# Another order of the work within an attention step of a token-mixer, attention and expert layer

## The chip, the cores and the metric

One core of a Trainium2 chip runs the whole program. The time is the device time of one execution in microseconds (us). The engines are TensorE (PE, with its weight loads PEld), VectorE (DVE), ScalarE (ACT), GpSimd (POOL) and SyncE (SP), which issues transfers.

## The reference

The layer works on 64 sequences of 256 tokens with 256 channels, in float32.

```python
h = _L0_tok_ref(log_dt, inv_A_real, A_imag, B_ri, x, 256)       # a long convolution kernel per channel
h = h + attn(_layernorm(h))
h = h + ffn(_layernorm(h))

# attn: 16 heads of width 16, causal
Q, K = rope(proj(Wq, bq)), rope(proj(Wk, bk))                   # only the real half is kept
scores = where(causal, einsum('bhqd,bhkd->bhqk', Q, K) / sqrt(16), -1e10)
att = softmax(scores, axis=-1)
y = einsum('bhqk,bhkd->bhqd', att, V);  return y @ Wo.T + bo

# ffn: 8 experts, the two best of each token, a capacity per expert in order of tokens
k_probs, k_idx = top_k(softmax(xf @ router_w.T), 2)             # then normalised to sum 1
rank = (cumsum(one_hot(flat_e)) - 1)[flat_e];  keep = rank < capacity
out = silu(buf @ w1) @ w2                                       # summed back with k_probs, plus x
```

## The kernel before

The program is three parts, one after the other: `token_mixer`, `attention_and_routing` and `expert_mlps`. The change lies in the second. It handles one sequence of 256 tokens in a step, as two tiles of 128, and a step holds work of four sequences at once: for sequence p the second half of attention, for p+1 the scores and their row maxima, for p+3 the first layer norm and the projections, for p-1 the routing. The function `stages(i, p)` says which of these a step has (`s3`, `s2`, `s1` and `r`). `pipeline` runs seven steps, a loop with four steps in its body, and five more, 68 in all.

Each engine has its own `step(i, p)`, a list of instructions in an order written out by hand, and semaphores tie the lists together. An engine takes its list strictly in order; a wait in it holds all that follows.

The maxima. TensorE fills the two banks of `psm` in turn with scores of p+1, twelve times a step (`scores(k)`, L1043 and L1047, `k` from 0 to 11). Before fill k it waits that VectorE has reduced fill k-2 (`m_red`). VectorE's `maxima(k)` (L861) does that. `some(ks)` stands on both engines for a list of k. After the twelfth, TensorE turns the maxima (L1148), VectorE splits them into three bfloat16 parts (`msplit`, L917 to L920, the last signals `nT_ready`). SyncE writes them to memory (L537) and, when that has landed, loads them as three more rows under the queries of the next step's `q_st` (L542). That step's first matmul waits for this (`max_in`).

The exponentials. TensorE computes transposed scores of p with the maxima already in them (`scores_t(k)`, L993 and L998, `k` from 0 to 5) into the two halves of `pse`; ScalarE takes the exponential (`exps(k)`, L602); TensorE multiplies with the values (`weigh(half, a)`, L1015 and L1017) into `psb`; ScalarE copies that (`weighted`, L587); TensorE turns it (`turn_sums(half)`, L1028) into `psa`; VectorE divides by the sums (`divide(half)`, L848 to L852); when both halves are there, TensorE turns y (`transposes`, L971), it is split in a high and a low part (L590, L45) and projected (`project_tokens`, L1068).

The routing of p-1. TensorE turns the normalised rows, forms the logits (`by_token`, L1076) in `psa`; VectorE copies them (L886) and picks the two best (`choose()`, L777 to L809), with a few maxima in between; TensorE counts (`counts()`, L1083 to L1087); VectorE reads the ranks (`locate()`, L815, L817) and later works out slots (`place()`). In `choose()` and its neighbours, `note` counts an instruction, `fence` waits for all counted ones, `link` does both.

The projections of p+3. VectorE normalises (L765), TensorE turns the rows (L971), and after the high and low parts projects queries (L1059), values (L1068) and keys (L1059). VectorE multiplies by the rotation (`rotate`, L871). GpSimd splits queries and keys in three bfloat16 parts, SyncE writes them (L553) and loads them into the stacks with twelve transfers (L570).

SyncE's step is, in this order: the load of the next input rows `x` (L531), the maxima out (L537) and in (L542), the token rows (L548), the split parts out (L553), the stacks in (L570), the base rows out (L576). `psa` is shared by the turned rows, the logits, the turned sums and the ranks, one after the other.

The lines that set the order of TensorE around the maxima, at the end of its step:

```python
some((10, 11))
if s3:
    pe.wait_ge(y_ready, 2 * n)
    transposes(psb, y, yT_pe)
if s2:
    pe.wait_ge(m_red, 12 * num(i, p, 1))
    nc.tensor.transpose(psm[0:J * NH, 1, 0:P], nmax[:].rearrange("q j g s -> q (j g s)"), ident[:]).then_inc(nT_pe, 1)
```

Of the kernel before, what the change touches and what calls it, by code (L numbers as in the profile page):

```python
# [9 lines left out]
ALU = mybir.AluOpType  # L10
# [297 lines left out]
def attention_and_routing(nc, h0, rows, slots, out, parts, maxes, w_qk, w_v, w_o, router, b_qk, b_v, b_o, rope,  # L308
# [21 lines left out]
    with ExitStack() as ctx:  # L330
# [253 lines left out]
        def _(act):  # L584
# [8 lines left out]
            def step(i, p):  # L593
# [21 lines left out]
                if s3:  # L615
                    exps(2)
                    exps(3)
                    weighted(0)
                    exps(4)
# [3 lines left out]
                if s3:  # L623
                    exps(5)
                    weighted(1)
                    act.wait_ge(yT_pe, n)
                    copy_high(yT, psb, yT_high)
# [85 lines left out]
        def _(dve):  # L713
# [11 lines left out]
            def step(i, p):  # L725
# [46 lines left out]
                def choose():  # L772
# [27 lines left out]
                    some((4,))  # L800
# [3 lines left out]
                    some((5,))  # L804
                    fence()
                    link(v.tensor_tensor(rt[:, 1], rt[:, 1], cst[:, 0], ALU.mult))
                    link(v.tensor_reduce(tie[:, 1], rt[:, 1], AX.X, ALU.max))
# [73 lines left out]
                some((0, 1, 2, 3))  # L881
                if s1:
                    dve.wait_ge(x_in[m], 16 * pairs(i, p, 3))
                if r:
                    dve.wait_ge(lg_pe, n)
                    v.tensor_copy(lg[:].rearrange("q j e -> q (j e)"), psa[:, 0:J * E]).then_inc(lg_ready, 1)  # L886
                    choose()
                else:
                    if s1:
                        moments(x0[:, m], 0, var1)  # L890
                    some((4, 5))
                if s3:
                    divide(0)
                some((6, 7))
                if s1:
                    dve.wait_ge(rstd1, n3)

                    if not first(i, p, 2):
                        dve.wait_ge(xT_pe, num(i, p, 2))
                    normalise(xn, x0[:, m], 0, xn_ready)  # L900
                if r:
                    locate()
                some((8, 9))
                if s3:
                    divide(1)
                some((10, 11))
                if s3:
                    dve.wait_ge(yT_high, num(i, p))
                    low(v, yT[:, 1].rearrange("q a t -> q (a t)"), psb[:], yT[:, 0].rearrange("q a t -> q (a t)"))\
                        .then_inc(yT_ready, 1)  # L910
                if s2:
# [8 lines left out]
                    v.tensor_tensor(msplit[:, 2], mrest[:], msplit[:, 1], ALU.subtract).then_inc(nT_ready, 1)  # L920
                if s1:
# [39 lines left out]
        def _(pe):  # L961
# [13 lines left out]
            def step(i, p):  # L975
# [133 lines left out]
                if s3:  # L1109
                    if not first(i, p, -1):  # L1110

                        pe.wait_ge(h1_ready, num(i, p, -1))
                    weigh(0, 0)
                if r:
                    pe.wait_ge(x2T_ready, num(i, p, -1))
                    by_token(psa, x2T, wr, lg_pe)
                if s3:
                    scores_t(3)
                    weigh(0, 1)
                some((4, 5))  # L1120
                if s3:
                    scores_t(4)
# [3 lines left out]
                some((6, 7))  # L1126
                if s3:
                    scores_t(5)

                    weigh(1, 0)  # L1130
                    weigh(1, 1)

                    pe.wait_ge(y_ready, 2 * (n - 1) + 1)
                if r:
                    counts()
                some((8, 9))
                if s3:
                    if r:
                        pe.wait_ge(rank_read, num(i, p, -1))
                    turn_sums(1)  # L1140
                some((10, 11))
                if s3:
                    pe.wait_ge(y_ready, 2 * n)
                    transposes(psb, y, yT_pe)
                if s2:
# [3 lines left out]
                                        ident[:]).then_inc(nT_pe, 1)  # L1149
                if s1:  # L1150
# [387 lines left out]
```

## Time and profile before

| | |
|---|---|
| time, median of 3 runs | 4516.65 us (4500.81 to 4525.53) |
| the profiled execution, its span | 4477.1 us |
| TensorE busy | 3956.7 us (88%) |
| VectorE busy | 2833.6 us (63%) |
| GpSimd, ScalarE busy | 1935.2 us (43%), 1154.8 us (26%) |
| memory traffic over the span | 59 GB/s |

The profile is of one execution; the page gives its span, from the first to the last instruction, and what lies around it is in the time alone. Attention and routing run from about 300 to 2410 us, the mixer before and the experts after. Busy time of TensorE counts a matmul from its start to its modelled end, so it is longer at the lower clock for the same work. The granted clock (PEclk) is a share of the full 2.4 GHz; 0.50 is the lower level of 1.2 GHz. A "step" in what follows is cut from one turning of the maxima (L1148) to the next.

### The profile page before, as it was taken

To read this page: it belongs to the slowest core of one execution; us is meant where nothing else is said; L and a number is where in the kernel's file an instruction comes from. 1 tells how busy PE (TensorE), PEld (TensorE's weight loads), DVE (VectorE), ACT (ScalarE), POOL (GpSimd) and SP (SyncE) were. 2 spreads that over 40 slices of the span, in tenths; PEclk is the share of its full clock that TensorE was granted. 3 is DMA by queue.
4 is the path that set the end of the run, shared out by engine and by line. 5 is a ranking of instruction groups with operands and counts; after the bars stand their busy time and mean duration, and the time that the engine had idled before them with its cause. 6 is when DMAs were issued, how large, how long until landed. Compare 5 with 4: busy or idle time off the path is not lost. (4 is left out here: it accounts for less than half of the span.)

```text
span 4477.1 us, 86026 instructions
## 1 busy us (share of the span) xinstructions
PE 3956.7 (88%) x28288; PEld 2990.8 (67%) x28288; DVE 2833.6 (63%) x7786; ACT 1154.8 (26%) x1906; POOL 1935.2 (43%) x1739
## 2 busy tenths in 40 slices
PE   3759898888988888898884999999999999999998
PEld 2535555545555554555442998889898898889897
DVE  9946667667766766776663555555565555655554
ACT  4712222222222222222221221122212221212221
POOL 1223434444344444444432354545454454545444
PEclk9968878888887888888886999999999999999999
DMA  3522222232222223222321223221211213232211
GB/s 71 135 80 63 66 63 57 62 68 63 60 66 62 65 60 69 62 60 66 70 52 46 49 32 63 41 51 26 42 23 24 48 28 61 43 61 43 36 28 22
DMA packets 258226, 244.55 MB, mean 55 GB/s; under 512 B 87033, under 2 KB 226409, under 8 KB 257952
## 3 DMA queue, kind: packets, MB, share of 16 engines
q1 hardware_dynamic: 176256, 159.83, 14.9%
q0 software_dynamic: 72512, 66.55, 9.8%
q10 hardware_dynamic: 9184, 14.68, 1.0%
q8 instruction: 152, 2.49, 0.3%
q14 instruction: 122, 1.00, 0.1%
HBM read 144.82 MB, written 120.89 MB: 59 GB/s over the span
## 5 line engine op out<-in xcount | busy, mean ns | idle before, releaser
L1458 PE MATMUL ps_y<-wb,hT 128*128 128x256 f32 x7872 | 975.8, 286 | 0.9 <-DVE hT L45 0.9
L1458 PEld LDWEIGHTS ps_y<-wb,hT 128*128 128x128 f32 x7872 | 959.6, 194 | 1.4 <-DVE hT L45 1.3
L1443 PE MATMUL ps_h<-xT_f,wa 128*128 128x512 f32 (+1 forms) x4224 | 934.7, 380 | 2.7 <-DVE xT_f L45 2.7
L1443 PEld LDWEIGHTS ps_h<-xT_f,wa 128*128 128x128 f32 x4224 | 763.5, 189 | 148.6 <-issue 3.0
L1339 ACT ACTIVATE h_raw<-ps_h 128x512 f32<-128x512 f32 (+1 forms) x704 | 406.2, 579 | 1540.7 <-PE ps_h L1443 1519.1
L1294 POOL DMA_INDIRECT x<-token_rows,tok_in x348 | 374.9, 1077 | 913.7 <-DVE ys L1407 808.9
L861 DVE TENSOR_REDUCE nmax<-psm 128x2 f32<-128x512 f32 (+1 forms) x768 | 509.8, 686 | 402.6 <-PE psm L1047 399.7
L602 ACT ACTIVATE pt<-pse 128x1024 f32<-128x1024 f32 x384 | 388.8, 1024 | 1090.8 <-PE pse L998 1089.0
L1316 POOL DMA_INDIRECT out_rows<-ys,tok_out x328 | 533.5, 1627 | 102.7 <-issue 102.7
L654 POOL TENSOR_TENSOR rstd<-rstd,halfneg 128x2 f32<-128x2 f32 x128 | 91.5, 715 | 1083.3 <-DVE rstd L751 1082.9
L1407 DVE TENSOR_SCALAR ys<-ps_y,x 128x256 f32<-128x256 f32 x328 | 144.0, 479 | 596.0 <-PE ps_y L1458 596.0
L45 DVE TENSOR_TENSOR hT<-h_raw,hT 128x512 fp32r<-128x512 f32 (+1 forms) x704 | 472.6, 671 | 29.7 <-issue 5.6
L40 DVE CAST hT<-h_raw 128x512 fp32r<-128x512 f32 (+1 forms) x704 | 317.2, 451 | 185.4 <-ACT h_raw L1339 184.4
L1043 PE MATMUL psm<-k_st,q_st 48*128 48x128 bf16 (+1 forms) x2048 | 346.9, 280 | 16.2 <-DVE rc L871 7.4
L993 PE MATMUL pse<-q_st,k_st 51*128 51x128 bf16 (+1 forms) x2048 | 184.1, 290 | 174.0 <-DMA q_st<-max_parts 171.8
L703 POOL DMA_INDIRECT expert_slots<-tag,slot x256 | 253.5, 990 | 73.0 <-issue 69.6
L1047 PE MATMUL psm<-mask,identb 128*128 128x256 bf16 (+1 forms) x768 | 282.4, 368 | 0.0
L1043 PEld LDWEIGHTS psm<-k_st,q_st 48*128 48x128 bf16 x2048 | 131.0, 104 | 181.8 <-issue 133.1
L993 PEld LDWEIGHTS pse<-q_st,k_st 51*128 51x128 bf16 x2048 | 66.9, 104 | 260.5 <-issue 213.4
L303 PE MATMUL ps_mix<-gen,c_in 128*128 128x256 f32 x512 | 136.4, 427 | 107.7 <-DVE gen L268 62.3
L998 PE MATMUL pse<-mask,identb 128*128 128x256 bf16 (+1 forms) x768 | 224.5, 383 | 0.0
L1015 PE MATMUL psb<-pt,vaug 128*32 128x256 f32 x2048 | 205.6, 481 | 15.6 <-ACT pt L602 15.6
(170 smaller groups left out, 4861.0 us busy)
## 6 DMA issues: line engine op xcount, KB each, us to landing
split_parts<-split SPq DMA_DIRECT2D x64, 384.0 KB
token_rows<-xa SPq DMA_DIRECT2D x64, 264.0 KB, 2.2
h<-mixed SPq DMA_DIRECT2D x128, 128.0 KB, 2.3
x<-h SPq DMA_DIRECT2D x64, 256.0 KB, 9.3
out_rows<-base SPq DMA_DIRECT2D x64, 256.0 KB, 9.8
q_st<-split_parts SPq DMA_DIRECT2D x128, 96.0 KB
k_st<-split_parts SPq DMA_DIRECT2D x128, 96.0 KB
c_in<-in_cT SPq DMA_DIRECT2D x64, 128.0 KB, 2.8
```

What stands on the lines that cost most here:

```text
L40: return engine.tensor_copy(out, x)
L45: return engine.tensor_tensor(out, x, high_part.bitcast(FP32), ALU.subtract)
L602: nc.scalar.activation(pt[:, k, :], pse[:, k % 2].rearrange("q a t -> q (a t)"), ACT.Exp).then_inc(e_exp, 1)
L703: g_.indirect_dma_start(slots, bass.IndirectOffsetOnAxis(slot[:, q, k, j:j + 1], 0), tag[:, q, j:j + 1], None, bounds_check=ROWS - 1, oob_ ...
L861: v.tensor_reduce(nmax[:, j, g, s0:s0 + ns], psm[:, k % 2].rearrange("q (s t) -> q s t", s=ns), AX.X, ALU.max, negate=True).then_inc(m_red, 1)
L1043: mm(psm[:, k % 2, s * w:(s + 1) * w], q_st[rows, (p + 1) % 4, s0 + s, j * P:(j + 1) * P], k_st[rows, (p + 1) % 4, s0 + s, 0:w], start=(s ...
L1047: mm(psm[:, k % 2].rearrange("q (s t) -> q s t", s=ns)[:, :, w - P:w], identb[:], mask[:, 0, 0:ns], start=False, stop=True).then_inc(m_pe, 1)
L1294: nc.gpsimd.indirect_dma_start(x[:, b, t, :], None, rows, bass.IndirectOffsetOnAxis(tokens[:, t:t + 1], 0), bounds_check=N - 1, oob_is_err ...
L1316: nc.gpsimd.indirect_dma_start(out, bass.IndirectOffsetOnAxis(tok_out[:, b, t:t + 1], 0), ys[:, b, t, :], None, bounds_check=N - 1, oob_is ...
L1339: nc.scalar.activation(h_raw[:, fb % HB, 0:w], ps_h[:, fb % HB, 0:w], ACT.Silu)\
L1443: hmm = mm(ps_h[:, fb % HB, 0:w], wa[:, p, a, kc, fb * P:(fb + 1) * P], xT[:, o, kc, 0:w], start=(kc == k == 0), stop=(kc == KC - 1 and k ...
L1458: ymm = mm(ps_y[:, t // 2, t % 2], hT[:, b, a, fb, t * P:(t + 1) * P], wb[:, p, o, fb], start=(fb == k == 0), stop=(fb == FB - 1 and k == 2))
```

## The change

Three of the hand-written lists are put in another order. No instruction is added or taken away.

TensorE: the transposed scores 3, 4 and 5 and the fills 4 to 11 move ahead. In the first half of the step stand now, in turn, scores_t(3), fills 4 and 5, weigh(0, 0), scores_t(4), fills 6 and 7, the logits, weigh(0, 1), scores_t(5), fills 8 to 11. Then come turn_sums(0), both calls of weigh(1, .), the turning of the maxima, the counts, turn_sums(1) and the transposes of y.

VectorE: the maxima 4 to 7 come ahead of the copy of the logits, 8 to 11 into `choose()`, in four places. After divide(0) stands the split of the maxima, then the normalisation, `locate()`, divide(1) and the low parts.

ScalarE: the exponentials 4 and 5 come ahead of the copies of the weighted sums 0 and of `ex`.

```diff
--- before.py
+++ after.py
@@ -615,13 +615,13 @@
                 if s3:
                     exps(2)
                     exps(3)
+                    exps(4)
                     weighted(0)
-                    exps(4)
+                    exps(5)
                 if r:
                     act.wait_ge(dif_ready, num(i, p, -1))
                     nc.scalar.activation(ex[:], dif[:], ACT.Exp).then_inc(ex_ready, 1)
                 if s3:
-                    exps(5)
                     weighted(1)
                     act.wait_ge(yT_pe, n)
                     copy_high(yT, psb, yT_high)
@@ -797,14 +797,18 @@
                     fence()
                     link(v.scalar_tensor_tensor(L2, oh[:, 0], NEG, L, ALU.mult, ALU.add))
                     note(v.tensor_reduce(top[:, 1], L2, AX.X, ALU.max))
-                    some((4,))
+                    some((8,))
                     fence()
                     note(v.tensor_tensor(rt[:, 1], L2, bc(top[:, 1]), ALU.is_equal))
                     v.tensor_tensor(dif[:], top[:, 1], top[:, 0], ALU.subtract).then_inc(dif_ready, 1)
-                    some((5,))
+                    some((9,))
                     fence()
-                    link(v.tensor_tensor(rt[:, 1], rt[:, 1], cst[:, 0], ALU.mult))
-                    link(v.tensor_reduce(tie[:, 1], rt[:, 1], AX.X, ALU.max))
+                    note(v.tensor_tensor(rt[:, 1], rt[:, 1], cst[:, 0], ALU.mult))
+                    some((10,))
+                    fence()
+                    note(v.tensor_reduce(tie[:, 1], rt[:, 1], AX.X, ALU.max))
+                    some((11,))
+                    fence()
                     link(v.tensor_tensor(oh[:, 1], cst[:, 0], bc(tie[:, 1]), ALU.is_equal))
                     v.tensor_tensor(chosen[:], oh[:, 0], oh[:, 1], ALU.add).then_inc(chosen_ready, 1)
 
@@ -878,9 +882,10 @@
                         for k in ks:
                             maxima(k)
 
-                some((0, 1, 2, 3))
+                some((0, 1, 2, 3, 4, 5))
                 if s1:
                     dve.wait_ge(x_in[m], 16 * pairs(i, p, 3))
+                some((6, 7))
                 if r:
                     dve.wait_ge(lg_pe, n)
                     v.tensor_copy(lg[:].rearrange("q j e -> q (j e)"), psa[:, 0:J * E]).then_inc(lg_ready, 1)
@@ -888,26 +893,9 @@
                 else:
                     if s1:
                         moments(x0[:, m], 0, var1)
-                    some((4, 5))
+                    some((8, 9, 10, 11))
                 if s3:
                     divide(0)
-                some((6, 7))
-                if s1:
-                    dve.wait_ge(rstd1, n3)
-
-                    if not first(i, p, 2):
-                        dve.wait_ge(xT_pe, num(i, p, 2))
-                    normalise(xn, x0[:, m], 0, xn_ready)
-                if r:
-                    locate()
-                some((8, 9))
-                if s3:
-                    divide(1)
-                some((10, 11))
-                if s3:
-                    dve.wait_ge(yT_high, num(i, p))
-                    low(v, yT[:, 1].rearrange("q a t -> q (a t)"), psb[:], yT[:, 0].rearrange("q a t -> q (a t)"))\
-                        .then_inc(yT_ready, 1)
                 if s2:
                     dve.wait_ge(nT_pe, num(i, p, 1))
 
@@ -918,6 +906,20 @@
                     link(v.tensor_tensor(mrest[:], nT, msplit[:, 0], ALU.subtract))
                     link(v.tensor_copy(msplit[:, 1], mrest[:]))
                     v.tensor_tensor(msplit[:, 2], mrest[:], msplit[:, 1], ALU.subtract).then_inc(nT_ready, 1)
+                if s1:
+                    dve.wait_ge(rstd1, n3)
+
+                    if not first(i, p, 2):
+                        dve.wait_ge(xT_pe, num(i, p, 2))
+                    normalise(xn, x0[:, m], 0, xn_ready)
+                if r:
+                    locate()
+                if s3:
+                    divide(1)
+                if s3:
+                    dve.wait_ge(yT_high, num(i, p))
+                    low(v, yT[:, 1].rearrange("q a t -> q (a t)"), psb[:], yT[:, 0].rearrange("q a t -> q (a t)"))\
+                        .then_inc(yT_ready, 1)
                 if s1:
                     dve.wait_ge(xT_high, n3)
                     low(v, xT[:, 1].rearrange("q a t -> q (a t)"), psa[:], xT[:, 0].rearrange("q a t -> q (a t)"))\
@@ -1107,46 +1109,44 @@
                     scores_t(2)
                 some((2, 3))
                 if s3:
+                    scores_t(3)
+                some((4, 5))
+                if s3:
                     if not first(i, p, -1):
 
                         pe.wait_ge(h1_ready, num(i, p, -1))
                     weigh(0, 0)
+                    scores_t(4)
+                some((6, 7))
                 if r:
                     pe.wait_ge(x2T_ready, num(i, p, -1))
                     by_token(psa, x2T, wr, lg_pe)
                 if s3:
-                    scores_t(3)
                     weigh(0, 1)
-                some((4, 5))
-                if s3:
-                    scores_t(4)
+                    scores_t(5)
+                some((8, 9, 10, 11))
+                if s3:
                     if r:
                         pe.wait_ge(lg_ready, num(i, p, -1))
                     turn_sums(0)
-                some((6, 7))
-                if s3:
-                    scores_t(5)
-
                     weigh(1, 0)
                     weigh(1, 1)
+                if s2:
+
+                    pe.wait_ge(m_red, 12 * num(i, p, 1))
+                    nc.tensor.transpose(psm[0:J * NH, 1, 0:P], nmax[:].rearrange("q j g s -> q (j g s)"),
+                                        ident[:]).then_inc(nT_pe, 1)
+                if s3:
 
                     pe.wait_ge(y_ready, 2 * (n - 1) + 1)
                 if r:
                     counts()
-                some((8, 9))
                 if s3:
                     if r:
                         pe.wait_ge(rank_read, num(i, p, -1))
                     turn_sums(1)
-                some((10, 11))
-                if s3:
                     pe.wait_ge(y_ready, 2 * n)
                     transposes(psb, y, yT_pe)
-                if s2:
-
-                    pe.wait_ge(m_red, 12 * num(i, p, 1))
-                    nc.tensor.transpose(psm[0:J * NH, 1, 0:P], nmax[:].rearrange("q j g s -> q (j g s)"),
-                                        ident[:]).then_inc(nT_pe, 1)
                 if s1:
                     pe.wait_ge(xn_ready, num(i, p, 3))
                     transposes(psa, xn, xT_pe)
```

## Rows read from the trace of the kernel before

**Rows 1.** Windows: us, busy (count) of PE, PEld, DVE, ACT, POOL, PEclk, DMA, GB/s.

```profile
1598.70:1625.20 26.50, 24.72 (x234) 15.20 (x234) 22.91 (x75) 8.91 (x13) 14.04 (x14) 1.00 0.21 40
1625.20:1662.70 37.50, 31.16 (x235) 17.65 (x235) 21.93 (x75) 9.25 (x13) 14.00 (x14) 0.77 0.29 83
...
sum 2065.80, PE 1814.50 PEld 1055.79 DVE 1399.50 ACT 571.87 POOL 863.41; mean PE 28.80 PEld 16.76 DVE 22.21 ACT 9.08 POOL 13.71
```

**Rows 2.** Waits from 500 to 2350 us: total us, times, longest.

```profile
PE pse L993 <- DMA q_st<-max_parts: 144.4, 31, 7.7
```

**Rows 3.** Timeline: start us, us, engine, line, instruction; two starts of a step.

```profile
1605.53 0.40 PE L993 MATMUL pse<-q_st,k_st 51*128 51x128 bf16 x8
...
1606.26 0.86 DVE L871 SCALAR_TENSOR_TENSOR rc<-psm,bqk,rot 128x256 f32<-128x256 f32 x2
...
1632.89 0.86 DVE L871 SCALAR_TENSOR_TENSOR rc<-psm,bqk,rot 128x256 f32<-128x256 f32 x2
...
1637.48 0.61 PE L993 MATMUL pse<-q_st,k_st 51*128 51x128 bf16 x8 [5.25 <-DMA q_st<-max_parts]
```

**Rows 4.** Timeline of SyncE's queue in these steps.

```profile
1625.15 0.40 SPq L531 DMA_DIRECT2D x<-h  x1
1627.25 1.04 SPq L537 DMA_DIRECT2D max_parts<-msplit  x2
1635.37 0.56 SPq L542 DMA_DIRECT2D q_st<-max_parts  x2
```

**Rows 5.** Line 537 in this step, the two writes of the maxima.

```profile
DMA to landing us min/median/max: 2.0/4.8/7.6
```

**Rows 6.** Timeline of TensorE, the work that changes places.

```profile
1612.92 0.40 PE L993 MATMUL pse<-q_st,k_st 51*128 51x128 bf16 x8
...
1613.78 0.64 PE L1015 MATMUL psb<-pt,vaug 128*32 128x256 f32 x8
...
1614.57 0.39 PE L1043 MATMUL psm<-k_st,q_st 48*128 48x256 bf16 x2
...
1615.65 0.39 PE L993 MATMUL pse<-q_st,k_st 51*128 51x256 bf16 x4
```

**Rows 7.** Timeline of the routing chain up to the projections.

```profile
1611.93 1.06 PE L1076 MATMUL psa<-wr,x2T 128*128 128x8 f32 x8
...
1615.80 0.69 DVE L861 TENSOR_REDUCE nmax<-psm 128x2 f32<-128x512 f32 x1
...
1617.77 0.17 DVE L809 TENSOR_TENSOR chosen<-oh 128x16 bf16<-128x16 f32 x1
...
1622.21 0.66 PE L1028 MATMUL psa<-ident,ov 128*128 128x128 f32 x4 [0.40 <-DVE carry L817]
...
1623.22 0.25 DVE L848 RECIPROCAL rsum<-psa 128x16 f32<-128x16 f32 x1
...
1624.05 0.66 PE L971 MATMUL psb<-ident,y 128*128 128x128 f32 x4
...
1626.12 1.68 PE L1068 MATMUL psb<-wo,yT 128*128 128x256 f32 x12
...
1626.88 0.28 DVE L920 TENSOR_TENSOR msplit<-mrest,msplit 32x128 bf16<-32x128 f32 x1
...
1629.38 0.68 DVE L933 TENSOR_TENSOR h<-psb,hb 128x512 f32<-128x512 f32 x1
```

**Rows 8.** TensorE's clock: three windows (columns of rows 1), two waits of the timeline.

```profile
1636.00:1653.00 17.00, 15.52 (x98) 7.14 (x98) 5.03 (x17) 5.01 (x6) 9.67 (x10) 0.50 0.35 85
...
1493.00:1496.50 3.50, 3.50 (x20) 3.47 (x19) 3.24 (x17) 0.60 (x1) 0.00 (x0) 0.56 0.74 189
...
1441.50:1461.50 20.00, 20.00 (x128) 9.25 (x131) 9.94 (x32) 6.24 (x8) 9.43 (x9) 0.50 0.35 80
...
1439.36 0.40 PE L993 MATMUL pse<-q_st,k_st 51*128 51x128 bf16 x8 [2.92 <-DMA q_st<-max_parts]
...
1801.53 0.40 PE L993 MATMUL pse<-q_st,k_st 51*128 51x128 bf16 x8 [1.19 <-DMA q_st<-max_parts]
```

## Prediction

> **What bounds the kernel now.** I read the page's slices first: the granted clock sits at eight tenths in the part that belongs to attention and routing and at nine or ten elsewhere, so that part is where time can move. Next, a table of windows cut at the transposition of the maxima (L1148), which occurs once a step [rows 1]. It shows two kinds of step in turn: one of 26.5 us at clock 1.00, one of 37.5 us at 0.77, with 235 matmuls in each. The sum row covers 63 steps in 2065.8 us, 32.8 us each, 65.6 us a pair; to both sides lie the mixer and the experts, which the change leaves alone. Third, who waits for whom: TensorE waits 144.4 us in 31 pieces for one transfer, that of the maxima into the query stack, 4.7 us each and at most 7.7 [rows 2]. The timeline shows which step has this wait: the long one [rows 3].
>
> Why every second step? I call K the start of the second key rotation (L871) and S the first score matmul of a step. In the quick step S is at 1605.53 and K at 1632.89, 27.4 us apart, and without a wait the next S would come 26.5 us after the last. The S that is late, at 1637.48, comes 31.2 us after the K before last (1606.26) [rows 3]. SyncE's queue fills that time: splits out, twelve loads of the stacks, the store of the base rows, the load of the next input at 1625.15, the maxima at 1627.25, their return only at 1635.37 [rows 4]. The two transfers of the maxima took 2.0 and 7.6 us to land, issued together [rows 5]: most of the 8.1 us between them and the return is old traffic ahead of them. So the pair of steps is 31.2 us of this chain of transfers plus the late step from S to K, on average 65.6 - 31.2 = 34.4 us. That late step does the quick step's work, 27.4 us; its other 7.0 us are the clock: 17 us at 0.50 right after the wait [rows 8].
>
> **The change, part by part.** No instruction is added or taken away; two links of the routing chain become a note and a fence with a maximum between, which costs nothing while the maximum is wanted anyway. It is all order.
>
> *First half.* Before the router's logits (L1076) TensorE now has four more things: score block 3 (1612.92 to 1613.78, 0.86 us), fills 4 to 7 (the first pair spans 1614.57 to 1615.65, so 2 x 1.08) and block 4 (0.39 in its row and the mask behind it, about 0.6), together 3.6 us [rows 6]. The logits began 6.40 us after S (1605.53 to 1611.93); they will begin at about 9.7, since a start of step that comes later against the rotation saves some 0.3 us of the first fill's wait. ScalarE and VectorE are idle enough there to follow: a block's exponential is 1.0 us and a maximum 0.7.
>
> *From the logits to y.* Before, the transposes of y began 12.1 us after the logits (1611.93 to 1624.05) [rows 7]. Now: logits to the first maximum inside the choice, 3.9 us (1611.93 to 1615.80). TensorE by then has done its 0.99 of logits (1611.93 to 1612.92), 0.79 of weighing (1613.78 to 1614.57), block 5 and two fills, 3.4 us, and stands at fill 10 for the maximum, about 1.1 us. The four maxima at 0.7 with the small operations between end at +6.9, the choice at +7.2. TensorE turns the sums (about 0.55), weighs twice (1.6) and turns the maxima at +8.0 to +8.3. VectorE, which comes to the split of the maxima next, then takes 1.1 us for it (four linked operations of about 0.28), 0.7 for the normalisation, which has as many elements as L933 [rows 7], about 0.4 for the ranks: +10.5. Turning the second sums, dividing and turning y took 1.84 us (1622.21 to 1624.05), of which the division at 1623.22 was held 0.35 us by a maximum: 1.5. So y's transposes are at +12.0, the same 12.1 as before: what the choice gains by taking four maxima instead of two, TensorE's wait for split, normalisation and ranks gives back. The queue behind the division is what matters: everything up to the projections follows it.
>
> *From y to the next step.* 2.07 us to the output projection as before. The split is no longer between the two low parts, so VectorE's placing and residual (L933, 5.33 us after y's transposes) come 0.9 us earlier, and the projections run on without the 0.3 us that the input's low part cost them.
>
> *Sum, a step without a wait.* 9.7 + 12.0 + 2.07 + 5.6 = 29.4 us against 26.5. I add a fall of the clock: TensorE is now idle or only transposing for nearly 6 us before the projections. The trace has it in some steps with smaller gaps: the stretch 1493.0 to 1496.5 at 0.56, in the projections [rows 8]. The bounds are 0 and 1.8 us (3.5 us of projections at half speed); VectorE's chain up to K lies beside them and hides part, so I take 0.6, a third. S to S is then 30.0 us, S to K 30.2.
>
> *The maxima leave earlier.* Ready 18.9 us after the K before last in place of 20.9 (1626.88 + 0.28). SyncE cannot use it: it is at the input load until 18.9 and would send them at about 19.4 in place of 21.0. One of the pair lands at once, the other behind the traffic [rows 5], so I take nothing for it; the bounds are 0 and 1.6 us. In a late step SyncE stands waiting for the maxima, but there nothing is late. What is gained: nothing; and this is the point of the forecast, as the 31.2 us start at a K and end at an S whatever lies between. The quick step's extra 3.5 us fall into this chain and cost nothing, but shrink the wait: S lay 0.7 us ahead of its K and now lies 0.2 ahead, so from 31.2 - 25.8 = 5.4 to 31.2 - 29.8 = 1.4 us on average, and from 7.7 to 3.7 at most.
>
> A page bears on the previous point. The Trainium skill, "DMA: Bandwidth & Descriptors", section "Queues, rings and completion order", says that one copy is split over rings of up to 16 engines, that each engine takes its ring in order, and that completion is not first in, first out over the queue. By that rule an earlier issue buys nothing for the piece behind a loaded engine, and the sum stays; were the whole queue free early, it would be smaller by up to 1.6 us a pair. The trace agrees with the rule (2.0 and 7.6 us for two writes issued together).
>
> *The clock.* A wait of 1.19 us left it at full; one of 2.92 us (1439.36) was followed by 20 us at the lower level [rows 8]. With waits spread about 1.4 us as they were about 5, I put a third (0.35) of the late steps in the cold. Late step: 30.2 warm, 37.2 cold (the same 7.0). Pair: 31.2 + 0.65 x 30.2 + 0.35 x 37.2 = 63.9 us, 1.7 below 65.6. Over 31.5 pairs that is 55 us. The span is 4477.1 us, 39.6 below the median of the runs, which has what lies around it; the difference is taken from the median: 4516.65 - 55 = 4462 us.
>
> **The rivals.** *A, nearly no late step goes cold.* For it: 1.4 us is near the waits that did no harm. Against: the fall before the projections leaves the engine less busy into the wait. Pair 31.2 + 30.2 = 61.4, minus 4.2 x 31.5 = 132: 4385 us. *B, slower: nearly all late steps still go cold.* The place is the start of the step after the wait; the price is 7.0 us on a step that is itself 2.8 us longer. Pair 31.2 + 37.2 = 68.4, plus 2.8 x 31.5 = 88: 4605 us; with four of five cold 4561. It decides from six late steps in ten, (65.6 - 61.4) / 7.0. For it: all long waits did so, and the added gaps in mid-step. The Trainium skill, "TensorE: Matmul & The Clock Gate", section "Why this matters for your kernels", warns against gaps between bursts of matmuls, and by it the change, which adds gaps, makes B likelier. The trace agrees that a gap ends in a fall (0.50 after 5.25 us). *C, the early maxima do shorten the chain by 1.6 us.* Then no step waits and each takes 30.0: 60.0 a pair, 4340 us. Against: the landing of 7.6 us. *D, cold and warm balance,* or the change is hidden altogether: within 22 us of 4517.
>
> **How the numbers follow.** Forecast 0.36, A 0.20, C 0.07, D 0.12, B 0.25. The forecast's own range is 4430 to 4500 us. The range is 4370 to 4605, which leaves out C and the far end of B. A difference of 0.5%, 23 us, is about what a measurement tells from none. Faster by more: 0.33 of the forecast, A, C and little of D, 0.60; within 0.13; slower, B and a little, 0.27.
>
> **What would show it.** In the windows by step: quick steps near 30 us at clock 0.9 to 1.0, fewer than half of the steps near 37 to 38. In the waits: the sum for the maxima's transfer down from 144 to under 50 us. In the timeline: logits 9.7 us after S, TensorE idle about 2 us between the turned maxima and the second sums, S still 31 us after the K before last where it waits. Wrong if K to S falls clearly below 31 us in waiting steps, if the quick step is longer than 31 us (it then sets the time), or if the clock returns later than 17 us after the wait.

## The result, and the profile of the changed kernel

The changed kernel takes 4710.1 us (median of four runs, 4687.46 to 4713.16) against 4521.1 us for the kernel before in the same comparison: a ratio of 1.041, with a 95% interval of 1.036 to 1.047. The forecast of 4462 us is wrong in its sign, and the time lies above its range. The profiled execution took 4711.27 us, its span 4709.4 us, 232 us longer than the span of before.

From the page of the changed kernel, the span, the busy times and the granted clock in 40 slices:

```profile
span 4709.4 us, 85963 instructions
...
PE 4055.0 (86%) x28223; PEld 3140.1 (67%) x28288; DVE 2893.9 (61%) x7786; ACT 1163.9 (25%) x1906; POOL 1941.5 (41%) x1739
...
PEclk9968877677787787777877699999999999999999
```

The mixer and the experts are at nine tenths as they were. The attention part, slices 4 to 23, has fallen from eight to seven tenths: nearly all of the loss is there.

Windows of the changed kernel (the columns of [rows 1]). First three steps, cut at the transposition of the maxima, which is now L1137, and the sum over 63 steps; then two stretches inside the step of 34.1 us, and the start of a cold step:

```profile
1541.30:1575.50 34.20, 27.87 (x237) 18.28 (x234) 23.73 (x75) 9.22 (x12) 14.03 (x14) 0.85 0.25 55
1575.50:1609.60 34.10, 27.97 (x237) 18.44 (x235) 23.67 (x75) 9.22 (x12) 14.05 (x14) 0.85 0.29 62
1609.60:1651.90 42.30, 36.60 (x237) 21.03 (x234) 22.82 (x75) 9.22 (x12) 14.02 (x14) 0.63 0.31 66
...
sum 2287.20, PE 1902.48 PEld 1195.23 DVE 1458.63 ACT 578.67 POOL 864.23; mean PE 30.20 PEld 18.97 DVE 23.15 ACT 9.19 POOL 13.72
...
1573.00:1576.40 3.40, 3.02 (x38) 1.59 (x30) 1.43 (x8) 0.60 (x1) 0.00 (x0) 0.52 0.48 140
...
1579.80:1586.60 6.80, 6.24 (x28) 5.84 (x29) 4.12 (x20) 1.20 (x2) 0.00 (x0) 0.51 0.10 37
...
1481.00:1505.00 24.00, 24.00 (x149) 10.48 (x152) 11.84 (x34) 6.89 (x9) 10.42 (x10) 0.51 0.36 70
```

The steps no longer alternate. Their mean is 36.3 us (2287.2 / 63) against 32.8 of [rows 1]; the 3.5 us more, times 63, are 221 of the 232 us. They come in two kinds: 47 steps of about 34.2 us, and 16 with a clock under 0.72 of 42.4 us on average. Of those 16, 12 begin where the loop over four steps turns round, which it does 13 times, and one where it ends. So of the 221 us, about 131 are the cold steps (16 x 8.2) and the other 89 are the quick step itself (63 x 34.2 = 2155 against 2066). Even the quick kind has two stretches at the lower of the clock's two levels (1.2 GHz), one before the maxima are turned and one through the projections.

Timeline of the changed kernel through one quick step (start us, us, engine, line, instruction, and in brackets how long the engine had been idle and for what), the rows that answer to [rows 3, 4, 6, 7]:

```profile
1555.92 0.40 PE L995 MATMUL pse<-q_st,k_st 51*128 51x128 bf16 x8
...
1556.03 0.88 DVE L875 SCALAR_TENSOR_TENSOR rc<-psm,bqk,rot 128x256 f32<-128x256 f32 x2 [0.72 <-PE psm L1061]
...
1565.47 0.96 PE L1078 MATMUL psa<-wr,x2T 128*128 128x8 f32 x8
...
1568.87 0.69 DVE L865 TENSOR_REDUCE nmax<-psm 128x2 f32<-128x512 f32 x1
...
1569.48 1.63 DVE L802 TENSOR_TENSOR rt<-rt,top 128x16 f32<-128x16 f32 x1
...
1569.81 1.25 POOL L668 TENSOR_TENSOR hb<-x,bo 128x512 f32<-128x512 f32 x1
...
1571.84 0.39 PE L1045 MATMUL psm<-k_st,q_st 48*128 48x256 bf16 x2 [1.61 <-DVE nmax L865]
...
1575.52 0.40 PE L1137 MATMUL psm<-ident,nmax 128*32 128x128 f32 x1
...
1577.28 0.81 SPq L537 DMA_DIRECT2D max_parts<-msplit  x2
...
1578.26 0.65 PE L1030 MATMUL psa<-ident,ov 128*128 128x128 f32 x4 [2.23 <-DVE carry L821]
...
1579.78 1.11 PE L973 MATMUL psb<-ident,y 128*128 128x128 f32 x4 [0.88 <-DVE y L856]
...
1582.31 2.93 PE L1070 MATMUL psb<-wo,yT 128*128 128x256 f32 x12 [0.56 <-DVE yT L45]
...
1585.07 0.57 SPq L542 DMA_DIRECT2D q_st<-max_parts  x2
...
1590.01 0.40 PE L995 MATMUL pse<-q_st,k_st 51*128 51x128 bf16 x8
```

The last row, the next S, has no wait for the maxima behind it: their return was issued at 1585.07, and the step was not done sooner. What stands there instead is in mid-step: an operation of 128x16 elements (L802) that takes 1.63 us, starting 0.33 us ahead of GpSimd's addition L668 and ending 0.05 us after it, TensorE waiting 1.61 us for the maximum behind it, then 2.23 us between the turned maxima and the second sums. The waits of the changed kernel from 500 to 2350 us (total us, times, longest) have that last one in nearly every step:

```profile
PE psa L1030 <- DVE carry L821: 118.5, 51, 2.4
```

### The profile page after: what moved, and what is told of

Its sections match the earlier page's. It is cut to its first block and busy times, and to the rows that moved or that the text cites. A ratio compares the mean times of both kernels' runs of the same rounds, so it can differ in the third digit from the quotient of the medians.

```text
span 4709.4 us, 85963 instructions
## 1 busy us (share of the span) xinstructions
PE 4055.0 (86%) x28223; PEld 3140.1 (67%) x28288; DVE 2893.9 (61%) x7786; ACT 1163.9 (25%) x1906; POOL 1941.5 (41%) x1739
## 5 line engine op out<-in xcount | busy, mean ns | idle before, releaser
L1049 PE MATMUL psm<-mask,identb 128*128 128x512 bf16 x767 | 275.2, 359 | 0.0
L1017 PE MATMUL psb<-pt,vaug 128*32 128x256 f32 x2048 | 226.8, 526 | 0.0
L1030 PE MATMUL psa<-ident,ov 128*128 128x128 f32 x512 | 101.3, 332 | 142.8 <-DVE carry L821 141.5
L1070 PE MATMUL psb<-wo,yT 128*128 128x256 f32 x768 | 187.3, 429 | 38.7 <-DVE yT L45 38.7
L1070 PEld LDWEIGHTS psb<-wo,yT 128*128 128x128 f32 x768 | 168.4, 327 | 64.2 <-DVE yT L45 64.2
```

Of the source, the lines that this page charges most:

```text
L1049: mm(psm[:, k % 2].rearrange("q (s t) -> q s t", s=ns)[:, :, w - P:w], identb[:], mask[:, 0, 0:ns], start=False, stop=True).then_inc(m_pe, 1)
L1070: last = mm(dst_[:, j * H:(j + 1) * H], xt[:, a, kc, j * P:(j + 1) * P], w[:, o, kc], start=(kc == k == 0), stop=(kc == 1 and k == 2))
```

## The experiments

Every kernel was timed beside the kernel before; the ratios are to that. The kernel before took 4482 to 4521 us in these comparisons, so between experiments only the ratios are compared. "Cold" is a step with a granted clock under 0.72.

**GpSimd's addition moved (x1).** The change, with hb = x + bo issued behind the base rows and ahead of the scatters:

```diff
-                    g_.tensor_tensor(hb[:, (p + 3) % 4], x0[:, m], ...)   # behind rsqrt(0, ...)
...
+                    g_.tensor_tensor(hb[:, (p + 3) % 4], x0[:, m], ...)   # behind base_ready
```

> The changed kernel with one GpSimd operation moved: the addition of the bias to the residual input (L668, 1.25 us) now runs between the base rows and the scatters instead of after the variance's power. In the changed kernel it lies exactly on the comparison L802 inside the choice, which takes 1.63 us there and 0.17 before. Theory (two engines share a path, and the addition holds the choice): L802 back near 0.2 us, fill 11 no longer waits 1.6 us, the first fall of the clock in mid-step (1573 to 1576 in the trace of the changed kernel) goes or shrinks; 1.5 to 2.5 us off each of about 60 steps, 90 to 150 us off 4710: 4560 to 4620. Rival (the clock alone sets the length, the held comparison is hidden beside it): within 20 us of 4710.

Measured: 4631.2 us, ratio 1.026 (1.023 to 1.029), a little above the range that the theory gave. L802 in the changed kernel and in x1 (ns, min/median/max over 64):

```profile
L802 DVE TENSOR_TENSOR rt<-rt,top x64: 166/1621/1842, 370.5 to 2642.9; 128x16 f32<-128x16 f32 x64
```

```profile
L802 DVE TENSOR_TENSOR rt<-rt,top x64: 164/165/227, 368.8 to 2541.6; 128x16 f32<-128x16 f32 x64
```

So the addition holds VectorE's small operation for 1.46 us. In the changed kernel L802 ends within 0.05 us of it whether it began 0.3 us ahead or behind its start. Moving it takes 1.6 us off the mean step of the traced execution (34.7; this execution was the fastest of five, and by the ratios it is 1.1): 1.1 in the steps that aren't cold (34.2 to 33.1), the rest because 11 are cold instead of 16. It should have given a quick step near 32.5, and in part did not. Three windows of x1, steps in turn:

```profile
1093.60:1127.60 34.00, 29.50 (x239) 19.58 (x236) 22.30 (x75) 9.22 (x12) 14.03 (x14) 0.80 0.29 62
1127.60:1161.60 34.00, 27.97 (x239) 18.05 (x236) 22.18 (x75) 9.22 (x12) 13.98 (x14) 0.85 0.31 71
1161.60:1192.60 31.00, 26.35 (x239) 17.25 (x236) 22.08 (x75) 9.22 (x12) 14.03 (x14) 0.89 0.24 54
```

The same work takes TensorE 26.35 us at 0.89 and 29.50 at 0.80. Where the clock falls longer, the time won goes back to it.

**The gaps of mid-step filled (x2).** Idle matmuls of 256 columns into a bank whose content has already been read, 18, 6 and 5 of them, ahead of the second sums, of y's transposes and of the output projection:

```diff
+                    for _ in range(18):
+                        mm(pse[:, 1, 1, 0:2 * P], identb[:], mask[:, 0, 0:2], start=True, stop=True)
                     turn_sums(1)
```

> The changed kernel with idle matmuls that nobody reads, of 256 columns, in three gaps of TensorE: 18 before the second turning of the sums, 6 before the transposes of y, 5 before the output projection (about 2.0, 0.7 and 0.6 us at the full clock, all where the engine waits for VectorE). Theory (the falls of the clock make a good part of the 34.1 us step against the 29.4 worked out without them): granted clock in the projections 1.0, y to the next step from 10.2 to about 8 us, step 31 to 32 us, 4530 to 4600. Rival (the projections hide behind VectorE at either clock): the clock is up but the time within 30 us of 4710, or later by the filling.

Measured: 4570.4 us, ratio 1.016 (1.009 to 1.023). Quick steps of 31.4 to 32.7 us at a clock of 0.91 to 1.00 in place of 34.2 at 0.85; mean 33.9, cold 11. TensorE does more and is done sooner: about 1.9 us of the quick step (34.2 to 32.3) was the clock.

**Both (x5).**

> The changed kernel with both edits of the first two experiments: the bias addition on GpSimd ahead of the scatters and idle matmuls in the three gaps. In x1 the turning of the maxima came 1.1 us earlier (18.3 after the rotation in place of 19.4) but the step stayed at 34.0 us, since the clock then fell at another place; in x2 the clock was up and the step 31.7 to 32.7. Theory (both causes are real and each covers part of the other): quick step near 30.3 us, close to the 30.0 that the prediction worked out; 4470 to 4530. Rival (they are one cause, the clock): as x2, 4570 within 20.

Measured: 4530.0 us, ratio 1.0065 (1.004 to 1.009). Two windows of x5, and its wait for the maxima from 500 to 2350 us:

```profile
497.60:527.80 30.20, 27.10 (x266) 17.79 (x263) 21.97 (x75) 9.11 (x12) 14.03 (x14) 1.00 0.29 67
...
2174.40:2204.90 30.50, 27.06 (x267) 17.77 (x265) 21.90 (x75) 9.11 (x12) 14.02 (x14) 1.00 0.21 35
```

```profile
PE pse L995 <- DMA q_st<-max_parts: 92.7, 39, 9.7
```

The step of 30.20 has 1.00 us of waiting for the maxima in it and that of 30.50 has 1.53 us idle where the loop turns round, so 29.2 and 29.0 us are their own, against the bare sum of 29.4. With the collision gone and the clock held, the quick step is what the forecast worked out, and as soon as it is shorter than the transfer chain, the wait of [rows 2] is back (92.7 us in 39). So the part of the working that dealt with dependences holds; two terms were missing in it. Fourteen steps are still cold, 43.2 us each, which is why the kernel is no faster than before. They have moved: 13 of them now begin with a wait for the maxima of 1.9 to 9.7 us, and only one at the turn of the loop. That is the way in which the forecast expected cold steps to come.

**Maxima turned and split late again (x7).** Only these two pieces of the change undone:

```diff
-                    nc.tensor.transpose(psm[0:J * NH, 1, 0:P], nmax[:]...   # ahead of counts, second sums
...
+                    nc.tensor.transpose(psm[0:J * NH, 1, 0:P], nmax[:]...   # behind transposes(psb, y, yT_pe)
```

> The changed kernel with the turning of the maxima (TensorE) and their split (VectorE) put back to where they stood before, behind the transposes of y and the low part of y; all else as changed. Theory (the mid-step split stands in the chain from the choice to y and keeps the second turning of the sums waiting 2.2 us, which also brings the clock down): that wait shrinks to about 1 us, the step from 34.1 to 32 or 33 us, the maxima are ready 3 us later but SyncE is late anyway: 4580 to 4650. Rival (the gap only moves, since ranks and normalisation are still in front, or the maxima are now late for the next step): 4680 to 4740.

Measured: 4583.5 us, ratio 1.021 (1.015 to 1.026); the steps that aren't cold take 31.7 us, 2.5 fewer than with the maxima early, and 19 are cold. TensorE's wait for VectorE's ranks ahead of the second sums falls from 118.5 us in 51 to 11.8 in 15. The early split is thus a dear part of the new order: it costs the idle 2.2 us and what the clock makes of them. That it bought nothing isn't shown, as the shorter steps of x7 wait for the maxima again (42.4 us in 24).

**Logits in their old place (x8).** TensorE's logits ahead of score block 3, fills 4 to 7 in the choice:

> The changed kernel with the logits and the choice back in their old place: TensorE weighs and forms the logits right after fill 3, VectorE takes maxima 4 to 7 inside the choice and 8 to 11 behind it; the early maxima turning stays. Theory (the 3.2 us by which the logits come later lengthen the chain logits, choice, ranks, sums, y, which has nothing to hide it): the choice is done long before the counts, the turning of the maxima is bound by TensorE's own work at about 16.5 us after the start of the step instead of 19.6; quick step 30 to 31 us; then the transfers bind again: 4480 to 4580. Rival (TensorE's order in the first half does not matter, the second half's gaps do): within 40 us of 4705.

Measured: 4644.8 us, ratio 1.032 (1.027 to 1.036). The maxima were turned earlier (17.4 us after K instead of 19.5), but steps of 31.5 and 36.9 us took turns, at clocks of 0.89 and 0.72. L802 takes 0.165 us in the median here, since the addition no longer falls on it, so up to 1.5 of the 2.1 us can be that collision's and not due to the place of the logits. The expected size was missed by far: 2 us won in the dependences brought 0.9% while the gaps behind them stay.

**Eight steps in the loop's body (x6, and x11 on the kernel before).**

```diff
-            with engine.Fori(1, B // 4 - 1) as i:
-                for p in range(4):
-                    step(i, p)
+            with engine.Fori(0, B // 8 - 1) as i:
+                for p in range(8):
+                    step(i * 2 + 1, p)
```

> The changed kernel with eight steps in the body of each engine's loop instead of four, so that seven loop ends replace fourteen. In the trace of the changed kernel every fourth step, the first of a body, starts about 1 us late with TensorE waiting for nothing shown, and is cold for 24 us: 42.4 us in place of 34.1. Theory (the loop's end makes the gap that drops the clock at the start of the step): half of these long steps go, 7 x 8.3 = 58 us less, 4640 to 4665. Rival (the long steps come from the transfer of the maxima or from a rhythm of the clock of its own, which four steps happen to match): still one in four, within 15 us of 4705.

> The kernel before with eight steps to a loop body, nothing else. Theory (before, the loop's end lies inside the wait for the maxima or beside it, so it costs nothing; only the changed order uncovers it): within 0.5% of the kernel before. Rival (the loop's end takes its share here too, as the 58 to 65 us of the changed kernel): 1 to 1.5% faster.

Measured: x6 4613.0 us, ratio 1.027 (1.022 to 1.031), five cold steps instead of 16, four of them where the loop turns round. x11 4473.0 us, ratio 1.000 (0.996 to 1.004). The same edit is worth 1.4% to the changed kernel and nothing to the one before. In the changed kernel the timeline has, ahead of the 24 us at 0.51 shown above, the row

```profile
1479.40 0.40 PE L995 MATMUL pse<-q_st,k_st 51*128 51x128 bf16 x8 [1.80 <-issue]
```

The return of the maxima had been issued at 1472.97, 6.4 us earlier; in the step shown above S came 4.9 us after it without a wait, so it isn't the transfer. At the turn of the loop TensorE is idle 1.8 us, where in most other steps S follows the last projection without a gap (so it is 1.8 us and not the 1 us of the expectation), and 24 us at the lower level follow. The idle time at the cold turns is 1.57 to 2.35 us; the one turn that didn't go cold had 1.47. But the length alone doesn't decide: with the gaps of mid-step filled (x5), the clock stayed at full over six starts of a step with 1.1 to 2.4 us idle ahead of each:

```profile
569.60:770.80 201.20, 174.04 (x1684) 116.78 (x1683) 142.28 (x491) 56.36 (x75) 88.58 (x90) 1.00 0.30 64
```

In the kernel before, from about 700 us on, every turn of the loop falls on the late step of a pair, which waits for the maxima anyway.

**The maxima's transfers in ScalarE's queue (x3).** The kernel before, with the two pairs of L537 and L542 moved from SyncE's queue to ScalarE's:

> The kernel before; only the transfers of the maxima (out, the wait, and in) are issued by ScalarE at the end of its step, in its own queue, instead of by SyncE. Theory (the chain of 31.2 us from a rotation to the start of the step after next is made by old traffic ahead of the maxima in SyncE's queue, and the wait then costs the clock): the return lands about 5 us after the maxima are split, no step waits, all are near 26.6 us at full clock: some 370 us less, 4130 to 4200. Rival (the same sixteen engines are busy, whatever the queue; only what is issued behind the other traffic waits): the return is as late as before, 4480 to 4560.

Measured: 4469.7 us, ratio 0.990 (0.987 to 0.993). Timeline of x3:

```profile
1021.53 0.80 ACTq L623 DMA_DIRECT2D max_parts<-msplit  x2
...
1027.29 0.59 ACTq L628 DMA_DIRECT2D q_st<-max_parts  x2
...
1029.62 0.61 PE L993 MATMUL pse<-q_st,k_st 51*128 51x128 bf16 x8 [3.06 <-DMA q_st<-max_parts]
...
1738.38 0.81 ACTq L623 DMA_DIRECT2D max_parts<-msplit  x2
...
1743.58 0.58 ACTq L628 DMA_DIRECT2D q_st<-max_parts  x2
...
1748.39 0.61 PE L993 MATMUL pse<-q_st,k_st 51*128 51x128 bf16 x8 [5.05 <-DMA q_st<-max_parts]
```

The theory missed by far; the time is 10 us under the rival's range. Nothing stands ahead of the maxima in that queue, and the return is issued 5.8 and 5.2 us after the write in these steps, against 8.1 in [rows 4]. But it then takes longer itself, as the second step shows (4.8 us from its issue to S). Over the steps that wait more than 1 us (30 before, 29 here; medians), from the write to the return it is 5.7 us in place of 7.4, from the return to S 4.2 in place of 2.1, and from K to S 31.1 in place of 31.3 (means 31.5 and 32.4). What was won on the way out was mostly lost on the way back, and the waits stay (146.4 us in 33). The Trainium skill has a rule for this in "DMA: Bandwidth & Descriptors", section "Issuing engines are not separate DMA queues": transfers of all issuing engines share 16 engines, and another issuer saves only the sequencer's time. The trace agrees in the main: another queue took 0.2 us off the median chain, and the kernel gained 1%.

**TensorE kept busy ahead of the wait (x4).** The kernel before, with 22 idle matmuls ahead of each step's wait for the maxima:

```diff
                     if k == 0:
+                        if not first(i, p, -1):
+                            for _ in range(FILL):
+                                mm(pse[:, 1, 1, 0:2 * P], identb[:], mask[:, 0, 0:2], start=True, stop=True)
                         pe.wait_ge(max_in[p % 2], 32 * pairs(i, p, 0))
```

> The kernel before with 22 idle matmuls of 256 columns (2.4 us at the full clock) between the last projection and the wait for the maxima at the start of each step. Theory (of the late step's 34.4 us, 7.0 are the clock, which falls because TensorE stands idle there): clock near 1.0 all through, a pair of steps 31.2 + 27.4 = 58.6 us against 65.6, 220 us less: 4280 to 4340. Rival (the clock falls all the same, or the filling delays the quick step more than it saves): 4500 to 4600.

Measured: 4377.0 us, ratio 0.969 (0.966 to 0.972), short of the theory's 4280 to 4340. Two steps are cold, the other 61 take 30.9 us. Waits from 500 to 2350 us; then one step, and a stretch at its end and into the next:

```profile
PE pse L997 <- DMA q_st<-max_parts: 40.3, 20, 6.9
...
1867.15:1897.92 30.77, 29.79 (x256) 19.81 (x256) 23.37 (x75) 9.00 (x13) 14.02 (x14) 0.89 0.33 74
...
1896.60:1903.30 6.70, 6.46 (x29) 5.61 (x29) 5.67 (x25) 1.19 (x2) 0.00 (x0) 0.50 0.36 113
```

The cold clock behind the wait is gone, which is what the change was to reach, from the other side. But it isn't the transfers alone that set the step now: only 20 starts still wait for them. The idle matmuls take their time in the quick steps too (28.7 us in place of 26.6), and in many steps a new fall of 6.7 us lies on the output projection and what follows, with TensorE busy in 6.46 of it. What brings this fall was not looked into.

**What is left of the change with every gap closed (x9), and the same remedies on the kernel before (x10).** x9 is x5 with the body of eight and 12 idle matmuls ahead of the wait; x10 is x4 with the body of eight, and so has 22 ahead of the wait and none in mid-step.

> The changed kernel with everything that the earlier runs named: the bias addition early, the three gaps filled (x5), eight steps to a loop body (x6), and 12 idle matmuls (1.3 us at the full clock) ahead of the wait for the maxima. In x5 the quick step was 30.5 us at a clock of 0.94 to 1.00, and 14 steps of 43 us were left, each begun by a gap at the start of the step. Theory (the changed order costs 30 to 31 us a step by its chain, all above that is the clock): at most a few cold steps, mean step 31 to 31.5 us, 4370 to 4430, which is about where the filled kernel before stands. Rival (the changed order has a further cost, or the chain of transfers now sets more waits): over 4470.

> The kernel before with the filled wait (x4) and eight steps to a loop body. In x4 steps were 28.6 to 32.8 us, mean 31.3, with the first step of each body some 2 us longer (32.3 to 32.8). Theory (a loop end costs its gap in either order once the transfers no longer hide it): 7 x 2 us less, 4355 to 4370. Rival (hidden by the transfers here): 4377 within 5.

Measured: x9 4412.3 us, ratio 0.987 (0.979 to 0.995); x10 4314.0 us, ratio 0.967 (0.958 to 0.976). Sixty-three steps take 2031.7 us in x9 and 1915.5 in x10. Of the 116 us between (98 by the medians), about 64 are six more cold steps (8 against 2, 10.6 us above the others), the rest 0.8 us in each other step. The eight cold steps of x9 all begin with a wait for the maxima behind the 12 idle matmuls, of 1.3 to 4.0 us; no wait in its other steps is longer than 1.7. One of them, and the sum of these waits from 500 to 2350 us:

```profile
1908.86 1.49 PE L987 MATMUL pse<-mask,identb 128*128 128x256 bf16 x12
...
1912.20 0.40 PE L998 MATMUL pse<-q_st,k_st 51*128 51x128 bf16 x8 [1.86 <-DMA q_st<-max_parts]
...
PE pse L998 <- DMA q_st<-max_parts: 24.5, 14, 4.0
```

So the new order shows no advantage over the old one in these two, but x9 had fewer idle matmuls ahead of the wait, and x9 with 22 was not tried. The body of eight brought nothing that can be told on the kernel before: 0.967 against x4's 0.969.

**All that helped, on the kernel before (x12).** x10 with x3:

> The three edits that helped the kernel before, in one: the filled wait (x4), eight steps to a loop body (x10) and the transfers of the maxima in ScalarE's queue (x3). In x3 the return of the maxima was issued 26 to 27 us after the rotation instead of 28 to 31 and the chain from rotation to start was 29 to 31 us instead of 31.4, but a wait of that length still cost the clock. Theory (with the clock held, the shorter chain counts in full): a pair of steps (29.8 + 27.4) = 57.2 us, but a step can't fall under 26.6 + 2.4 of filling = 29; mean step 29.0 to 29.6 against 30.4 in x10, 4240 to 4290. Rival (the two queues share the engines, and what one gains the loads of the stacks lose): 4300 to 4330, as x10.

Measured: 4329.7 us, ratio 0.961 (0.957 to 0.964), the best ratio of all, though not the time that the theory asked for; its interval overlaps x10's. Windows of x12:

```profile
1997.50:2028.20 30.70, 29.50 (x254) 19.71 (x256) 23.45 (x75) 9.06 (x13) 14.06 (x14) 0.89 0.34 70
...
1996.00:2002.80 6.80, 6.64 (x29) 5.57 (x29) 5.89 (x26) 1.20 (x2) 0.00 (x0) 0.50 0.36 107
...
sum 1902.40, PE 1772.73 PEld 1157.13 DVE 1443.80 ACT 568.38 POOL 865.24; mean PE 28.14 PEld 18.37 DVE 22.92 ACT 9.02 POOL 13.73
```

No step is cold. TensorE is busy for 29.5 of 30.7 us, the idle matmuls among them, so an earlier return of the maxima finds it occupied. The idle matmuls are perhaps too many now; fewer of them with this queue was not tried. The fall of x4 is still there (6.8 us at 0.50), and it too makes TensorE busy for longer.

## Why the prediction was wrong

**Right.** S to the logits: 9.7 us forecast, 9.55 measured (1555.92 to 1565.47). TensorE idle about 2 us between the turned maxima and the second sums: 2.23. The maxima leaving early buy nothing: SyncE wrote them 21.2 us after K (1556.03 to 1577.28), as before, and their return was issued at 29.0. The chain of transfers came back as the bound in x5, with S 32.6 us after K in the 32 steps that waited more than 1 us (median), as against 31.3 in the kernel before. The bare sum of 29.4 us was met once the two missing terms were taken out (29.0 and 29.2 in x5 without wait and turn).

**Wrong, from the logits to y.** Forecast 12.0 us, measured 14.3 (1565.47 to 1579.78). The first inner maximum came at 3.4 as against 3.9, but the maxima were turned at 10.05 instead of 8.0 to 8.3. The order of VectorE and GpSimd shifts against each other with the change, and L802 falls on GpSimd's addition: 1.46 us more (0.165 to 1.62), on the path through the maximum, fill 11 (TensorE idle 1.61 us) and the turned maxima. Another 1.1 us is the clock: the weighing that was priced at 1.6 us took 2.7 (1572.81 to 1575.52), in the first of the two falls. The working priced VectorE's operations at their durations in the old order and never asked what runs on GpSimd beside them in the new. The Trainium skill has the rule, in "SBUF — State Buffer", section "Who interferes with whom": a VectorE instruction with two SBUF inputs contends with a GpSimd one that reads SBUF. The trace agrees: both inputs of L802, rt and top, and both of the addition, x and bo, are in SBUF, and moving the addition brought the 0.165 us back (x1).

**Wrong, the clock in the quick step.** "I add a fall of the clock ... I take 0.6", with bounds of 0 and 1.8. There are two falls, 3.4 us at 0.52 and 6.8 us at 0.51. From y's transposes to the next S the sum has 7.7 us (2.07 + 5.6), the trace 10.2 (1579.78 to 1590.01). Filling the gaps gave back 1.9 us alone (x2), and 2.6 us on top of x1 (33.1 to 30.5). The bound was wrong because it assumed one fall of the length of [rows 8]; with gaps of 1.6, 2.2, 0.9 and 0.6 us in a row the lower level lasted three times as long (10.2 us against 3.5).

**Wrong, therefore, the cover.** The forecast rested on the quick step's extra time falling into a chain of 31.2 us. The text says that beyond 31 us the step itself sets the time; at 34.1 it does. What disappears then is the wait, 144 us in 31, and what takes its place is 34.2 us in every step: a mean pair of 68.4 without any cold step, already above 65.6.

**Not seen, the turn of the loop.** The cold steps were put at a third of the late ones, behind waits for the maxima. Most come at one step in four, behind the turn of the loop, and cost 8.2 us each (42.4 - 34.2), 131 us in all. Before, this was hidden in steps that were late anyway (x11: 1.000).

Rival B, slower at 4605 us, had the right direction and the right agent, the clock, but the wrong place: not the start of a step behind the wait, but the middle of each step and the turn of the loop. Its price, too, was counted on a quick step of 30, and the measured time lies beyond it.

## What to carry to other kernels

Before a step is costed in a new order, lay the other engines' rows beside it at their new offsets: a duration from the old order is only good if the same neighbours run beside it. Where a kernel is short of clock, count each gap that a new order opens on TensorE, small ones in a row above all, and ask first whether keeping it busy across the old gap doesn't give the gain more cheaply: 22 idle matmuls a step gave 3%, where the new order, with its gaps filled as far as it was tried and the longer loop body, gave 1.3%. A wait that covers something (here the turn of the loop) has to be priced with what comes out from under it.

## What the runs showed of the hardware that I had not expected

- One small VectorE operation (128x16, float32) took 0.165 us alone and 1.62 us beside a GpSimd addition of 1.25 us, ending with it, even where it had started 0.33 us ahead.
- An idle stretch of 1.8 us on TensorE at the turn of the loop was followed by 24 us at 0.51 with TensorE busy throughout (24.00 of 24.00 us). In x5, with the earlier gaps of each step filled, stretches of 1.1 to 2.4 us passed at 1.00.
- Another issuing queue shortened the way of the maxima out (median 7.4 to 5.7 us) and lengthened their way back (2.1 to 4.2).
- TensorE with 29 more matmuls in a step finished it 1.9 us sooner (x2), since the clock stayed at 0.91 to 1.00 instead of 0.85.
